# LSTM layer on eight cores: recurrent weights scaled per partition and block, identity loaded last

**Profiler page.** How to read it: one execution, slowest core, us unless ns; L and a number is a source line. 1 busy time by engine, 2 the same in 40 slices (tenths; PEclk the granted TensorE clock), 3 DMA queues, 4 the chain that set the end, 5 groups by cost and what they waited for, 6 DMA issues and landing times.

```text
span 156.6 us, 6281 instructions; the slowest of 8 cores (153.9 to 156.6 us)
## 1 busy us (share of the span) xinstructions
PE 144.8 (92%) x2454; PEld 121.5 (78%) x2454; DVE 110.8 (71%) x563; ACT 91.1 (58%) x434; POOL 16.9 (11%) x33
## 2 busy tenths in 40 slices
PE   6269978989999999999999999999999999999992
PEld 2025634657878777789899999999999999999981
DVE  1139678999899887775876676576667767776686
ACT  3020768777877867765746555565565554554542
POOL 6056150000000000000000000000012122121120
PEclk9969999999999999999999999999999999999998
DMA  3899300000000000000000000000000102002010
GB/s 65 158 271 205 141 0 6 2 0 4 0 4 2 0 4 0 4 2 4 0 6 4 0 4 4 0 4 8 0 4 4 57 0 72 6 0 73 4 67 19
DMA packets 2340, 4.74 MB, mean 30 GB/s; under 512 B 512, under 2 KB 896, under 8 KB 2304
## 3 DMA queue, kind: packets, MB, share of 16 engines
q1 hardware_dynamic: 2304, 4.27, 10.4%
HBM read 3.22 MB, written 1.05 MB: 27 GB/s over the span
## 4 chain that ended last, share of the span: by engine, by line
PE 84%; DVE 8%; issue 5%; ACT 2%; DVEq 0%
PE psum L615 38%; PE psum L603 20%; PE psum L534 18%; PE psum L527 7%; DVE xw_coarse L732 2%; PE psum L558 1%; DVE prod L813 1%; DVE prod L808 1%; ACT sig_if L463 1%; ACT tanh_c L472 1%; DVE x_lo L737 1%; DVE c L818 1%; DVE h_hat L767 1%; DVE ones L725 0%; PE psum L708 0%
## 5 line engine op out<-in xcount | busy, mean ns | idle before, releaser
L615 PE MATMUL psum<-h_hat,wh_hi 128*128 128x64 f16 x848 | 53.7, 193 | 1.0 <-DVE h_hat L767 1.0
L463 ACT ACTIVATE sig_if<-psum 128x128 f32<-128x128 f32 x106 | 29.8, 281 | 32.1 <-PE psum L615 31.9
L615 PEld LDWEIGHTS psum<-h_hat,wh_hi 128*128 128x128 f16 x848 | 38.9, 97 | 2.3 <-DVE h_hat L767 1.8
L615 PE MATMUL psum<-h_hat,wh_lo 128*128 128x64 f16 x544 | 40.1, 192 | 0.0
L808 DVE TENSOR_TENSOR prod<-sig_if,c 128x64 f32<-128x64 f32 x104 | 23.2, 223 | 22.7 <-ACT sig_if L463 22.7
L603 PE MATMUL psum<-xw_hi,eye_scaled 128*128 128x192 f32 (+1 forms) x102 | 32.9, 324 | 0.7 <-ACT tanh_g L465 0.7
L472 ACT ACTIVATE tanh_c<-c 128x64 f32<-128x64 f32 x104 | 20.9, 248 | 16.4 <-DVE c L818 16.4
L615 PEld LDWEIGHTS psum<-h_hat,wh_lo 128*128 128x128 f16 x544 | 29.3, 97 | 0.0
L603 PE MATMUL psum<-xw_lo,eye_scaled 128*128 128x192 f32 (+1 forms) x102 | 27.8, 273 | 0.0
L465 ACT ACTIVATE tanh_g<-psum 128x64 f32<-128x64 f32 x106 | 24.4, 230 | 0.0
L813 DVE TENSOR_TENSOR prod<-sig_if,tanh_g 128x64 f32<-128x64 f32 x106 | 23.1, 218 | 0.0
(11 more groups left out here) (84 smaller groups left out, 169.2 us busy)
## 6 DMA issues: line engine op xcount, KB each, us to landing
wx_raw<-Wx SPq DMA_DIRECT2D x2, 512.0 KB, 8.0
x_sb<-x SPq DMA_DIRECT2D x2, 512.0 KB, 8.8
wh_raw<-Wh SPq DMA_DIRECT2D x4, 256.0 KB, 8.9
y<-y_sb SPq DMA_DIRECT2D x3, 256.0 KB, 2.7
y<-y_sb SPq DMA_DIRECT2D x1, 192.0 KB, 2.2
eye_sb<-eye SPq DMA_DIRECT2D x1, 64.0 KB, 7.2
y<-y_sb SPq DMA_DIRECT2D x1, 64.0 KB, 2.2
bias_sb<-bias SPq DMA_DIRECT2D x1, 4.0 KB, 8.1
```

What stands on the lines that cost most here:

```text
L463: nc.scalar.activation(sig_if[:, m].rearrange("p f c -> p (f c)"), gate_psum(s, m)[:, 0:2 * COLS], ACT.Sigmoid, scale=unscale).then_inc(s_ ...
L615: done = nc.tensor.matmul(gate_psum(s, bank)[:, at * COLS:(at + 1) * COLS], weights[:, k, r], state[:, k, first:first + COLS], start=False ...
```

**Old kernel.**

| | us |
|---|---|
| median of 3 runs | 159.45 (158.39 to 159.67) |
| the profiled execution | 158.38 |
| its span, slowest core | 156.6 (cores 153.9 to 156.6) |
| PE busy | 144.8 (92%) |
| DVE busy | 110.8 (71%) |
| ACT busy | 91.1 (58%) |
| POOL busy | 16.9 (11%) |
| PE busy between 40 and 60 us | 20.00 of 20.00 |
| PE busy between 60 and 150 us | 89.34 of 90.00 |
| PE busy between 20 and 35 us | 12.56 of 15.00 |
| DVE busy between 20 and 35 us | 13.13 of 15.00 |

**Computes.**

```python
def reference(x, cond_1024, Wx, Wh, b):       # x (32, 256, 256), cond_1024 (32, 256) is h0
    xW = einsum('ntd,dg->ntg', x, Wx) + b     # Wx, Wh (256, 1024)
    def step(carry, xw_t):
        prev_h, prev_c = carry
        a = xw_t + prev_h @ Wh
        i, f, o = (sigmoid(a[:, n * 256:(n + 1) * 256]) for n in range(3))
        g = tanh(a[:, 768:])
        next_c = f * prev_c + i * g
        next_h = o * tanh(next_c)
        return (next_h, next_c), next_h
    c0 = zeros_like(cond_1024)
    _, hs = scan(step, (cond_1024, c0), swapaxes(xW, 0, 1))
    return x + swapaxes(hs, 0, 1)
```

**Change tried.** The power of two is now taken per partition and block, so w_scale, w_unscale and h_scale have one column for each block k, and h of block k is scaled by 2^8 times the power that its row of Wh was divided by. The product of both scales is then the constant ROW_SCALE. The two matmuls for the shared power leave the main path (the general path now computes it, with its own weights). VectorE scales Wh block 0 before the maxima of block 1. ScalarE makes eye_coarse, both 16-bit copies of the first half of x, and half of Wh block 1; VectorE scales the other half of it behind h_hat of step 0. TensorE waits for each piece of Wh where it is used. The identity is loaded behind Wh. The fillers ahead of the projections go from 20 to 3, those behind them from 3 + 8 to 12. ScalarE's renewal of h_hat is one instruction per block. GpSimd splits h0 before it copies x. Parts that only the general path runs are left out below.

```diff
-WARM_UP = 20
-BRIDGE = (3, 8)
+WARM_UP = 3
+BRIDGE = (3, 12)
 TOP_BANK = 1
 
 H_SCALE = 2.0 ** 14
 W_TOP = 2.0 ** 14
 W_LEAST = 2.0 ** -20
+W_LIMIT = 255.0
+H_BASE = 2.0 ** 8
+ROW_SCALE = W_TOP * H_BASE
 EXPONENT = 0x7F800000
 TOLERANCE = 2.0 ** -19
-DELTA_LIMIT = 2.0 ** -10 * H_SCALE
+DELTA_LIMIT = 2.0 ** -12 * H_BASE
...
-FIRST_PRODUCTS = [(0, tile) for tile in range(5)] + [(1, 0), (1, 1), (1, 2), (0, 5), (1, 3), (0, 6), (1, 4), (0, 7), (1, 5), (1, 6), (1, 7)]
+FIRST_PRODUCTS = [(k, tile) for k in range(BLOCKS) for tile in range(REGIONS)]
...
             sp.dma_start(bias_sb[:, :], bias).then_inc(s_bias, 16)
-            sp.dma_start(eye_sb[:, :], eye).then_inc(s_eye_in, 16)
             for k in range(BLOCKS):
                 for part in range(2):
                     sp.dma_start(wh_raw[:, k, gate_blocks(part)], Wh[:, k, gate_blocks(part)]).then_inc(s_wh[k][part], 16)
+            sp.dma_start(eye_sb[:, :], eye).then_inc(s_eye_in, 16)
             sp.dma_start(h0_sb[:, :], h0).then_inc(s_small, 16)
...
+            pool.wait_ge(s_small, 16)
+            for k in range(BLOCKS):
+                part = slice(k * ROWS, (k + 1) * ROWS)
+                pool.wait_ge(s_scale[k], 3)
+                nc.gpsimd.tensor_scalar(h0_scaled[:, part], h0_sb[:, part], w_unscale[:, k:k + 1], None, ALU.mult).then_inc(s_h0, 1)
+            pool.wait_ge(s_h0, 2)
...
             def renew(s):
 
                 for m in range(BLOCKS):
                     act.wait_ge(s_h[m], s.h_count)
-                nc.scalar.activation(h_hat[:, s.place, :, ROWS:ROWS + COLS], h_f32[s.sweep % 2][:, s.place], ACT.Copy,
-                                     scale=H_SCALE).then_inc(s_hat, 1)
-
-            def run(steps):
+                    nc.scalar.activation(own(h_hat[:, s.place], m), h_f32[s.sweep % 2][:, s.place, m], ACT.Copy,
+                                         scale=h_scale[:, m:m + 1]).then_inc(s_hat, 1)
...
                         cut_coarse(3, REST_OF_HALF)
-                        nc.scalar.activation(eye_scaled[:, :], eye_sb[:, :], ACT.Copy, scale=full_scale[:, 0:1]).then_inc(s_eye, 1)
+                        nc.scalar.activation(eye_scaled[:, :], eye_sb[:, :], ACT.Copy, scale=ROW_SCALE).then_inc(s_eye, 1)
...
             act.wait_ge(s_x[1], 16)
-            nc.scalar.activation(x_hi[:, 1, places(1)], x_sb[:, places(1), 1], ACT.Copy).then_inc(s_xhi[1][1], 1)
+            for k in range(BLOCKS):
+                nc.scalar.activation(x_hi[:, k, places(1)], x_sb[:, places(1), k], ACT.Copy).then_inc(s_xhi[1][k], 1)
             act.wait_ge(s_wx[1], 16)
...
             cut_coarse(5, FEW)
             cut_coarse(7, FEW)
-
-            act.wait_ge(s_scale, 3)
-            nc.scalar.activation(wh_hi[:, 1, CUT_BY_DVE:], wh_raw[:, 1, CUT_BY_DVE:], ACT.Copy, scale=w_scale[:, 0:1]).then_inc(s_whi["act"], 1)
-            act.wait_ge(s_scale, 6)
-            act.reg_load(unscale, un_scale[0:1, 0:1].bitcast(I32))
-
-            run(MAIN[1:])
+            act.wait_ge(s_eye_in, 16)
+            nc.scalar.activation(eye_coarse[:, :], eye_sb[:, :], ACT.Copy, scale=ROW_SCALE).then_inc(s_eye_coarse, 1)
+
+            act.wait_ge(s_scale[1], 2)
+            nc.scalar.activation(wh_hi[:, 1, gate_blocks(0)], wh_raw[:, 1, gate_blocks(0)], ACT.Copy, scale=w_scale[:, 1:2]).then_inc(s_whi["act"], 1)
+
+            run(MAIN[1:], 1.0 / ROW_SCALE)
...
                     pe.wait_ge(s_hi[0], t)
+                    if t == 1:
+                        pe.wait_ge(s_whi["dve"], 1)
                     recur(s, IFG0, 0)
                     pe.wait_ge(s_hi[1], t)
+                    if t == 1:
+                        pe.wait_ge(s_whi["act"], 1)
                     recur(s, IFG0, 1).then_inc(s_ifg[0], 1)
                     recur(s, IFG1, 0)
+                    if t == 1:
+                        pe.wait_ge(s_whi["dve"], BLOCKS)
                     recur(s, IFG1, 1).then_inc(s_ifg[1], 1)
                     recur(s, O, 0)
...
-            coarse_copied(pe, (0, TOP_BANK), WHOLE)
-            keep_warm(BRIDGE[0])
-            pe.wait_ge(s_eye_in, 16)
-            pe.wait_ge(s_wmax, W_PIECES + 3)
-            nc.tensor.matmul(psum[0:1, TOP_BANK, 0:P], top_half(row_pow2)[:, 0:1], top_half(eye_sb)[:, 0:P], start=True, stop=True,
-                             skip_group_check=True).then_inc(s_row, 1)
-            pe.wait_ge(s_row_max, 1)
-            nc.tensor.matmul(psum[:, TOP_BANK, P:P + 1], ones[0:1, 0:P], top_half(top_pow2)[:, 0:1], start=True, stop=True,
-                             skip_group_check=True).then_inc(s_all_max, 1)
+            coarse_copied(pe, (0,), WHOLE)
             keep_warm(BRIDGE[1])
             pe.wait_ge(s_eye_coarse, 1)
             inject(MAIN[1])
             pe.wait_ge(s_zero, 5)
-            pe.wait_ge(s_whi["dve"], BLOCKS)
-            pe.wait_ge(s_whi["act"], 1)
             run(MAIN[1:])
...
             def fresh_h(s, m):
 
                 dve.wait_ge(s_tanh_c[m], s.t + 1)
-                nc.vector.scalar_tensor_tensor(own(h_hat[:, s.place], m), sig_o[:, m], H_SCALE, tanh_c[:, m],
+                if s.t == 0:
+                    dve.wait_ge(s_scale[m], 1)
+                nc.vector.scalar_tensor_tensor(own(h_hat[:, s.place], m), sig_o[:, m], h_scale[:, m:m + 1], tanh_c[:, m],
                                                ALU.mult, ALU.mult).then_inc(s_hi[m], 1)
 
             def delta_h(s, m):
 
                 dve.wait_ge(s_h[m], s.h_count)
-                nc.vector.scalar_tensor_tensor(own(delta[:, s.place], m), h_f32[s.sweep % 2][:, s.place, m], H_SCALE,
+                nc.vector.scalar_tensor_tensor(own(delta[:, s.place], m), h_f32[s.sweep % 2][:, s.place, m], h_scale[:, m:m + 1],
                                                own(h_hat[:, s.place], m), ALU.mult, ALU.subtract).then_inc(s_hi[m], 1)
...
             dve.wait_ge(s_wx[0], 16)
             nc.vector.tensor_copy(wx_hi[:, 0], wx_raw[:, 0]).then_inc(s_wxhi["dve"], 1)
-            dve.wait_ge(s_x[1], 16)
-            nc.vector.tensor_copy(x_hi[:, 0, places(1)], x_sb[:, places(1), 0]).then_inc(s_xhi[1][0], 1)
+            rest_x(1, 0)
+            rest_x(1, 1)
             dve.wait_ge(s_wx[1], 16)
             nc.vector.tensor_copy(wx_hi[:, 1, gate_blocks(0)], wx_raw[:, 1, gate_blocks(0)]).then_inc(s_wxhi["dve"], 1)
 
             def largest(k, part):
 
                 dve.wait_ge(s_wh[k][part], 16)
-                at = 2 * k + part
-                nc.vector.tensor_reduce(w_max_of[:, at:at + 1], wh_raw[:, k, gate_blocks(part)].rearrange("p r n -> p (r n)"),
-                                        AX_X, ALU.max, apply_absolute_value=True).then_inc(s_wmax, 1)
+                nc.vector.tensor_reduce(w_max_of[:, k, part:part + 1], wh_raw[:, k, gate_blocks(part)].rearrange("p r n -> p (r n)"),
+                                        AX_X, ALU.max, apply_absolute_value=True).then_inc(s_wmax[k], 1)
+
+            def powers(k):
+
+                one = slice(k, k + 1)
+                dve.wait_ge(s_floor, 1)
+                dve.wait_ge(s_wmax[k], W_PIECES)
+                nc.vector.tensor_reduce(w_max[:, one], w_max_of[:, k], AX_X, ALU.max).then_inc(s_wmax[k], 1)
+                dve.wait_ge(s_wmax[k], W_PIECES + 1)
+                nc.vector.tensor_scalar(row_pow2[:, one].bitcast(I32), w_max[:, one].bitcast(I32), EXPONENT, None,
+                                        ALU.bitwise_and).then_inc(s_pow2[k], 1)
+                dve.wait_ge(s_pow2[k], 1)
+                nc.vector.reciprocal(row_inv[:, one], row_pow2[:, one]).then_inc(s_pow2[k], 1)
+                nc.vector.tensor_scalar(h_scale[:, one], row_pow2[:, one], H_BASE, None, ALU.mult).then_inc(s_scale[k], 1)
+                dve.wait_ge(s_pow2[k], 2)
+                nc.vector.tensor_scalar(w_scale[:, one], row_inv[:, one], W_TOP, None, ALU.mult).then_inc(s_scale[k], 1)
+
+            def unscale(k):
+
+                nc.vector.tensor_scalar(w_unscale[:, k:k + 1], row_pow2[:, k:k + 1], 1.0 / W_TOP, None, ALU.mult).then_inc(s_scale[k], 1)
+
+            def scale_wh(k, regions):
+
+                dve.wait_ge(s_scale[k], 2)
+                nc.vector.tensor_scalar(wh_hi[:, k, regions], wh_raw[:, k, regions], w_scale[:, k:k + 1], None,
+                                        ALU.mult).then_inc(s_whi["dve"], 1)
 
             def first_c(m):
 
@@ -890,42 +955,25 @@
                 dve.wait_ge(s_tanh_g[m], 1)
                 nc.vector.tensor_tensor(own(c, m), sig_if[:, m, 0], tanh_g[:, m], ALU.mult).then_inc(s_c[m], 1)
 
-            rest_x(1, 0)
-            rest_x(1, 1)
             largest(0, 0)
             largest(0, 1)
-            largest(1, 0)
+            powers(0)
+            unscale(0)
+            scale_wh(0, slice(0, REGIONS))
             dve.wait_ge(s_zero, 5)
             first_c(0)
-            largest(1, 1)
-            dve.wait_ge(s_wmax, W_PIECES + 1)
-            nc.vector.tensor_reduce(w_max[:, :], w_max_of[:, :], AX_X, ALU.max).then_inc(s_wmax, 1)
```

(124 more changed lines are left out.)

**After the run.** New time over old: 1.025, so slower.

| | before | after |
|---|---|---|
| median, us | 159.12 (158.39 to 159.67, 4 runs) | 163.02 (162.53 to 163.59, 4 runs) |
| ratio to before | | 1.025, 95% interval 1.0191 to 1.0308 |
| the profiled execution, us | 158.38 | 163.59 |
| its span, slowest core, us | 156.6 | 161.8 |

The account below looks back on a forecast made before the run. With TensorE busy almost without a gap from about 35 us, only the first recurrent sigmoid's time (23.36 us) was taken to count; 1.1 us earlier gives 159.45 - 1.1 = 158.35, say 158.3 us, range 157.3 to 159.8.

Parts of the forecast that it names:

- the later steps keep their length: Recurrent steps up to 35 us keep their length; from there TensorE is busy almost without a gap, with the same matmuls.
- the second renewal on ScalarE: ScalarE's second renewal of h_hat in a later step: claimed to meet an engine with slack.
- The start: Before the first recurrent step: its sigmoid moves from 23.36 to near 22.25 us, 1.1 us earlier.
- VectorE's sum: VectorE's tasks at the start, from 15.0 us, added up to 21.3 us, h_hat of both blocks by 21.7.
- the range that I gave: Whole kernel time: 157.3 to 159.8 us around the predicted 158.3 us.
- the way to the other side: TensorE idles from about 17.9 to 20.2 us, its clock falls, first steps lose 2.5 us: 160.9 us.

Follow-up runs that it names:

- run 40: Not a follow-up run: the two changed VectorE lines, with h_scale in place of H_SCALE, run 40 and 66 times.

**Why the prediction was wrong.**

**The main cause.** The kernel became 2.5% slower (159.12 to 163.02 us) because VectorE's two instructions that make h_hat and delta now read their scale from a column of a tile. Such an instruction takes 277 to 287 ns, with a number in its place 217 to 225 ns (means per core). With the column alone put into the kernel before, the time was 163.66 us (ratio 1.0286). With the number put back into the changed kernel it was 158.94 us (ratio 0.9979); this is possible with this input once the least power is set to 0.25, as all rows of Wh then have the same power.

**The step that failed: the later steps keep their length.** I had predicted 158.3 us, with no cost for any step behind the first, on the ground that TensorE is busy there almost all of the time (89.34 of 90.00 us) and its matmuls stay the same. The busy time was read wrongly. It did not move when the steps grew: on core 7, from 90 to 150 us, it was 60.00 us with 1350 matmuls before and 59.94 us with 1282 after. The ends of matmuls are modelled in the profile, and the matmuls counted as busy cover the wait for delta. The weight loads show the step better: the 33 groups of delta matmuls had 1.4 us of idle time before their loads in the kernel before and 4.6 us after (core 7 in both). A delta step is a closed chain: sigmoid, products, c, tanh_c, h, delta, matmuls, next sigmoid, 2.41 us long. The matmuls that need no new h fill its waits almost exactly (0.04 us were left before delta's loads in the kernel before), so that both the chain and TensorE look full. Two instructions of the chain that grow by 0.06 us each make the step 0.12 us longer. Over the last 29 steps, all of them delta steps, that is 3.5 us, measured as 38.58 to 40.49 and 31.48 to 33.06 us on core 7. The 23 steps ahead of them, most of them coarse, add 1.3 us, so that a core at the full clock needs 4.8 us more for its steps (128.94 to 133.75 us). The step from the first to the second sigmoid has 0.21 us of this, and with the column alone it has 0.10 us, so about 0.1 us of the 4.8 comes from something else in the change.

**What was left out of the sum.** The operand changed in the diff, `H_SCALE` to `h_scale[:, m:m + 1]`, in two lines that run 40 and 66 times. I looked only at the place where the tasks of the start were reordered, and counted the second renewal on ScalarE as the one cost of the later steps. The trace before had no row of the same shape with a column as scale, but it had two of the same operation (core 7), the low half of Wh with w_scale and the low part of the projected input with bias_sb as the column:

```profile
L746 DVE SCALAR_TENSOR_TENSOR wh_lo<-wh_raw,w_scale,wh_hi 128x256 f16<-128x256 f32 x8 | 3.8, 478 | 0.0
L753 DVE SCALAR_TENSOR_TENSOR xw_lo<-psum,bias_sb,xw_hi 128x512 fp32r<-128x512 f32 x16 | 11.8, 744 | 0.0
```

Their difference is 266 ns for 256 elements per partition, 1.04 ns each. Taken down from 256 to 64 elements, the first gives an estimate of 478 - 192 * 1.04 = 278 ns with a column, against 219 ns with a number. It leaves out that the second row reads PSUM, and it is what was measured afterwards. So the price of the column could be estimated before the change was run.

**ScalarE's renewal: right.** I said that it meets an engine with slack. With the split renewal alone in the kernel before, ScalarE had 11.4 instead of 5.9 us of this work and the ratio was 1.0016 (0.9991 to 1.0042). The Trainium skill says in "ScalarE: Activation LUTs", section "What ACT_TABLE_LOAD costs", that an activation with a number as scale and as bias takes 186 ns + 0.833 ns per element of a partition and each operand that is a column adds about 93 ns; by that, an estimate for 64 elements with one such operand is 332 ns, and the trace has 333 ns. The renewal of 128 elements with a number takes 293 ns in the kernel before, where the same figures give an estimate of 293 ns. A tanh_c of 64 elements takes 248 ns here, 85 ns less than the renewal with the column. So such an operand seems to cost ScalarE no less than VectorE, and yet costs this kernel nothing there.

**The start: right in kind, and VectorE's sum nearly exact.** I had added up VectorE's tasks to 21.3 us and the sigmoid at 22.25, 1.1 us earlier. On core 4 the second weight scale was made from 21.36 to 21.51 us, and the sigmoid came at 22.77. ScalarE's scaling of 512 columns took 0.72 us against the 0.7 of my sum; the sigmoid came 0.50 us behind it where I had put 0.25, and on core 7, at the full clock, 0.43. On core 4 the gain was 0.59 us, on the median core 1.8 us. What followed from it in the time is small: with the number put back the kernel took 158.94 us beside 159.20 of the kernel before, 0.3 us less where I had 1.1, and 1 is inside the interval of the ratio. On a core at the full clock 0.58 us of the gain was lost again in the steps behind it, and cores with a spell at the low clock lost more. So the time with the number lies inside the range that I gave, but with a quarter of the gain.

**The clock: named as the way to the other side, real, and not the cause.** I had warned that TensorE would idle to about 20.2 us and lose its clock, at a cost of 2.5 us, for 160.9 us in all. On core 4 it idled 1.9 us before 20.57 and worked at the clock of 0.50, 1.2 GHz, from 22 to 28 us, which made its steps 1.00 us longer than those of core 7; cores 0 and 1 had such a spell too. So the warning was right in kind, and its price 2.5 times too high. With eight more fillers no core of the profile lost its clock there, and the kernel still took 162.71 us, ratio 1.0225 (1.0185 to 1.0265). With the column alone in the kernel before, every core of the profile had the full clock from 14 to 150 us, at 163.66 us.

**The first step.** With the number put back, the largest loss that remains in the steps is 0.44 of the 0.58 us, between the first and the second sigmoid on core 5. There the pair of instructions that makes c takes 0.77 instead of 0.35 us. Two rows of the timeline of core 5 of that kernel (start us, us, engine, line, operation):

```profile
20.97 0.77 DVE L841 TENSOR_TENSOR c<-prod 128x64 f32<-128x64 f32 x2
21.05 0.61 POOL L432 CAST x_hi<-x_sb 128x512 fp32r<-128x512 f32 x1
```

GpSimd's copy of x, which the change moved behind the split of h0, now runs just then. The second c runs from 21.11 to 21.73 us, past the end of the copy at 21.66, and its tanh_c starts at 21.77, 0.55 us behind the first. The Trainium skill says in "SBUF — State Buffer", section "SBUF: two separate sides", that VectorE with two SBUF inputs and a GpSimd instruction that reads SBUF exclude each other for a whole instruction; the trace agrees with that here, as each c instruction has two SBUF inputs and the second ends 0.08 us behind the copy. No run moved the copy back, so this cause is read from the trace and not shown by an experiment. In the changed kernel the same copy falls on h_hat instead (21.49 to 22.09 us on core 7, the first h_hat 21.81 to 22.17), and the first step is 2.36 us.

**What to carry to other kernels.**

Read a diff for changed operands as well as for moved tasks, and multiply: 0.06 us more in an instruction of a recurrent chain, twice per step, was 4.7 us here over the whole kernel. A busy TensorE does not mean that a chain through it is slack; look at the idle time of the weight loads and follow one step from sigmoid to sigmoid. Where a scale is the same for all partitions, a number was cheaper than a column on VectorE.

**What the runs showed of the hardware that was not expected.**

- VectorE's scalar_tensor_tensor on 128x64, float32 to float16: 217 to 225 ns with a number as scale, 277 to 287 ns with a column of an SBUF tile (means per core, three kernels each).
- GpSimd's add of 128x128 (y_sb) next to it took 0.45 to 0.46 us on the mean in the three kernels in which VectorE reads a number and 0.56 us in the three in which it reads the column. Why is open.
- The same idle time of TensorE does not always bring the low clock: before eye_coarse 2.08 and 1.91 us on cores 1 and 4 did after the change, and so did 0.42 us on core 0, followed by 0.88 and 0.33 us; 0.57 us on core 2, followed by 0.33 and 0.48 us, did not, nor did 0.95, 0.88 and 0.33 us on core 2 with eight more fillers.
